# Cross network tower on one core: first-layer factor read from PSUM, last layers in the bank ring, four products in three float32r passes

## Chip, cores and metric

One core of a Trainium2 chip runs the whole program. The metric is the device time of one execution in microseconds (us); lower is better. The engines are TensorE (PE; its weight loads are shown as PEld), VectorE (DVE), ScalarE (ACT), GpSimd (POOL) and SyncE (SP).

## What is computed

1024 samples have 39 fields each; each field's id picks a row of 16 floats from its table. Three cross layers multiply the 39 looked-up rows with the layer's input, field by field and dimension by dimension, and mix all products with a matrix; the sums over the 16 dimensions go through a small network of three layers.

```python
x0 = e                          # (1024, 39, 16), gathered from the 39 tables
xk = e
for W in (f0, f1, f2):          # (39*39, 128), (128*39, 128), (128*39, 128)
    z = einsum('bfd,bgd->bfgd', x0, xk).reshape(b, f * g, d)
    xk = einsum('bpd,pm->bmd', z, W)
    outs.append(xk)
z = sum(concat(outs, axis=1), axis=-1)
h = maximum(concat([z, dense_ctx], axis=1) @ W_top1 + b_top1, 0)
h = maximum(h @ W_top2 + b_top2, 0)
y = h @ W_top3                  # (1024, 1)
```

## The kernel before

The 1024 samples are 8 **tiles** of 128, each of 4 **chunks** of 32, so 32 chunks (`ALL`). A chunk's 32 samples times 16 dimensions are 512 columns, one PSUM bank. Every engine runs the same program over chunks `g` and, in each, over 20 **slots** `u` (`SLOTS`): two halves of ten, the slot with `k = u % 10` covering four of the 39 fields (three for `k = 9`). Tables of constants at the top (`MULT_AT`, `L1_AT`, `SPLIT_LOW_AT`, ...) say in which slot an engine takes up which side job, so the order of each engine is written by hand. A slot of a tile, `ut`, counts 0 to 79 over its four chunks. "Chunk c" below is the chunk's place in its tile, 0 to 3.

**Second layer, the bulk.** In each slot `layer2` (PE, L479) fills two banks of a ring of `RING = 6` PSUM banks (`ps_ring`), each by three float32r matmuls of up to 512 columns (the value and the weight are each held as a high and a low part; low times low is left out). DVE multiplies a bank's four 128-column pieces with per-partition scalars of `x0t` and adds them into `acc` (L833, first ones L830) in slots with `k` in 1, 3, 4, 6, 8, 9. In `ON_ACT = (0, 2, 5, 7)` ACT multiplies them (L669), into `prod` for `k = 0` and else into `later` (two buffers), and POOL adds these (`fold`: L409, L413, L417, and L425 for `x2t`). `turns()` lists who takes the next bank; a user waits in `emptied` until the bank's user six turns before has been read.

**First layer, one chunk ahead.** SP loads the 39 rows three times over 117 partitions (`same`, x0) and seven arrangements of partners (`pairs[:, i]`). `front(n, i)` on DVE (L785) multiplies `pairs[:, i]` with `same` in place, for chunk `n = g + 2` in slots 6, 8, ..., 18 (`MULT_AT`); the first chunks have slots of their own (`FIRST_MULT_AT`). PE's `front` multiplies the seven products with `ws` into bank `ps_l1`, in slots 0, 2, ..., 12 (`L1_AT`) of chunk `n - 1`: five in float32 (L455, which the profile shows as two matmuls each), and those in `SPLIT = (2, 5)` in three float32r passes (L450). For a split one ACT first copies the high part `zh` (L647) and DVE subtracts for the low part `zl` (L810). ACT and DVE then take the result (L653, then L791 and L796 in slot 15, "take low").

**Third layer and the network of a tile,** during the next tile, all in a bank of their own, `ps_mlp`: `gram_of` (L488, in the ring) four times per chunk; then `tail`: the 39 products L499, three in each of the slots `ut` 15 to 27; the first layer (L515) in 31 to 34; the second (L524) in 38 and 39; the last (L534) in 43. ACT's `tail` reads between them. The last tile's tail runs at the end of the program.

POOL also starts the 320 gathers (L389): one per slot in chunk 0, ten per chunk later. `s_same_ps`, `s_zl`, `s_l1` and the like are semaphores.

```python
def front(n, i):                                    # DVE
    dve.wait_ge(s_pair[i], LAND * (n + 1))
    if i == 0:
        dve.wait_ge(s_same[n % 2], LAND * (n // 2 + 1))
    nc.vector.tensor_tensor(pairs[:, i, :], pairs[:, i, :], same[:, n % 2, :],
                            ALU.mult).then_inc(s_z1, 1)
```

Of the kernel before, what the change touches and what calls it, by code (L numbers as in the profile page):

```python
# [13 lines left out]
P = 128  # L14
# [51 lines left out]
FIRST_HIGH_AT = 16  # L66
FIRST_LOW_AT = 17
# [81 lines left out]


def build(nc, t_ids, t_first, t_table, t_ctx, t_wu, t_wl, t_w1, t_w2, t_top1, t_b1, t_top2, t_b2, t_top3,
          t_ident, t_mask, x0_dram, xt_dram, t_out):
    with ExitStack() as ctx:
# [57 lines left out]
        ps_mlp = bank("ps_mlp")  # L211
# [12 lines left out]
        s_pair = [sem(f"s_pair{i}") for i in range(PAIRS)]  # L224
        s_spread = sem("s_spread")
# [95 lines left out]
        def _(sp):  # L321
# [116 lines left out]
        def _(pe):  # L438
# [53 lines left out]
            def tail(t, ut):  # L492

                if L3_AT <= ut < L3_AT + FIELDS // L3_STEP:
                    if ut == L3_AT:
                        pe.wait_ge(s_gram, UNITS * CHUNKS * t)
                        wait(pe, s_yo, t - 1)
                    for f in range(L3_STEP * (ut - L3_AT), L3_STEP * (ut - L3_AT) + L3_STEP):
                        mm = nc.tensor.matmul(ps_mlp[:, 0:P], w2[:, f, :], gram[:, column(f), :],  # L499
# [3 lines left out]
                if ut in H1_AT:  # L503
                    m = H1_AT.index(ut)
                    if m == 0:
                        pe.wait_ge(s_sum3, t)
                        pe.wait_ge(s_sum2, t)
                        pe.wait_ge(s_sum1, t)
                        pe.wait_ge(s_ctx, LAND * t)
                    cols = slice(P * m, P * m + P)  # L510
                    for n, (w, x) in enumerate(((top1[:, 0, cols], sum1[:, :]),
                                                (top1[:, 1, cols], sum2[:, :]),
                                                (top1[:, 2, cols], sum3[:, :]),
                                                (top1c[:, cols], ctxt[:, :]))):
# [16 lines left out]
            def last_layer(t):
                pe.wait_ge(s_h2, t)
                for n in range(HID2 // P):
                    mm = nc.tensor.matmul(ps_mlp[:, 0:1], h2[:, n, :], top3[:, n:n + 1],  # L534
                                          start=(n == 0), stop=(n == HID2 // P - 1))
                mm.then_inc(s_y_ps, 1)
# [47 lines left out]
            for _ in range(WARM_UP):  # L584
                nc.tensor.matmul(ps_mlp[:, 0:P], ident[:, :], ident[:, :], start=True, stop=True)
# [3 lines left out]
            for g in range(ALL):  # L589
                t, c = g // CHUNKS, g % CHUNKS  # L590
                for u in range(SLOTS):
# [6 lines left out]
                    if t > 0:  # L598
                        if t == 1 and SLOTS * c + u == L3_AT:
# [8 lines left out]
        def _(act):  # L608
# [32 lines left out]
            def take_z_high(n, v):  # L641
                act.wait_ge(s_z1, PAIRS * n + SPLIT[v] + 1)
                e = split_turn(n, v) - Z_BUFS
                if e >= 0:
# [3 lines left out]
                               ).then_inc(s_zh, 1)  # L648

# [284 lines left out]
```

## Time and profile before

| | us |
|---|---|
| median of 3 runs | 1311.54 (1309.66 to 1312.22) |
| profiled execution, its own time | 1310.29 |
| its span, first to last instruction | 1308.5 |
| PE busy | 1263.3 (97%) |
| DVE busy | 1076.8 (82%) |
| POOL busy | 994.9 (76%) |
| ACT busy | 789.0 (60%) |
| chain that ended last | PE 83%, DVE 11%, issue 3%, DMA 2% |

A busy PE isn't PE at its peak: matmuls overlap, so what a matmul costs is read from the distance between starts, or from the pieces of the chain that ended last. Times of a stretch are given from the span's start.

### The profile page before, as it was taken

To read this page: it belongs to the slowest core of one execution; us is meant where nothing else is said; L and a number is where in the kernel's file an instruction comes from. 1 tells how busy PE (TensorE), PEld (TensorE's weight loads), DVE (VectorE), ACT (ScalarE), POOL (GpSimd) and SP (SyncE) were. 2 spreads that over 40 slices of the span, in tenths; PEclk is the share of its full clock that TensorE was granted. 3 is DMA by queue.
4 is the path that set the end of the run, shared out by engine and by line. 5 is a ranking of instruction groups with operands and counts; after the bars stand their busy time and mean duration, and the time that the engine had idled before them with its cause. 6 is when DMAs were issued, how large, how long until landed. Compare 5 with 4: busy or idle time off the path is not lost.

```text
span 1308.5 us, 20227 instructions
## 1 busy us (share of the span) xinstructions
PE 1263.3 (97%) x5676; PEld 981.4 (75%) x5676; DVE 1076.8 (82%) x3310; ACT 789.0 (60%) x2634; POOL 994.9 (76%) x708
## 2 busy tenths in 40 slices
PE   2898999999999999999999999999999999999998
PEld 2566777877778777887778877788777877778777
DVE  3799998789986898878997899878998789986883
ACT  1456666466655666556665566655666466655672
POOL 6889888768886788858886788867888768853563
PEclk9999999999999999999999999999999999999999
DMA  5443332123222332223222242222223133222000
GB/s 180 104 107 87 95 96 63 54 50 69 63 55 58 46 72 62 61 48 65 60 63 56 48 71 63 64 46 56 63 64 69 48 51 68 62 55 56 2 1 1
DMA packets 182087, 81.95 MB, mean 63 GB/s; under 512 B 139740, under 2 KB 151005, under 8 KB 181975
## 3 DMA queue, kind: packets, MB, share of 16 engines
q1 hardware_dynamic: 103518, 70.80, 21.5%
q10 hardware_dynamic: 68216, 7.29, 3.9%
q0 software_dynamic: 10240, 2.58, 2.5%
q8 instruction: 45, 0.74, 0.2%
q14 instruction: 68, 0.55, 0.1%
HBM read 74.12 MB, written 6.49 MB: 62 GB/s over the span
## 4 chain that ended last, share of the span: by engine, by line
PE 83%; DVE 11%; issue 3%; DMA 2%; POOL 1%; ACT 0%; SPq 0%; ACTq 0%; POOLq 0%; DVEq 0%
PE ps_ring L479 57%; PE ps_l L455 10%; DVE acc L833 8%; PE ps_mlp L499 5%; PE ps_ring L488 4%; PE ps_l L450 3%; PE ps_mlp L515 2%; PE ps_mlp L524 1%; DVE pairs L785 1%; DMA pairs<-x_dram 1%; DVE x1l L791 1%; POOL emb L389 1%; DVE sum_next L796 1%; PE ps_mlp L564 1%; DMA x_dram<-emb 0%
## 5 line engine op out<-in xcount | busy, mean ns | idle before, releaser
L833 DVE SCALAR_TENSOR_TENSOR acc<-ps_ring,x0t,acc 128x128 f32<-128x128 f32 x2816 | 768.6, 341 | 143.9 <-PE ps_ring L479 143.3
L409 POOL TENSOR_TENSOR prod<-prod,later 128x1024 f32<-128x1024 f32 x192 | 460.6, 2399 | 214.5 <-ACT later L669 212.8
L479 PE MATMUL ps_ring<-wh,x1h 128*128 128x512 f32 (+1 forms) x1280 | 588.2, 460 | 15.4 <-DVE acc L833 13.4
L669 ACT ACTIVATE later<-ps_ring,x0t 128x128 f32<-128x128 f32 x1536 | 418.5, 384 | 303.0 <-PE ps_ring L479 282.9
L479 PE MATMUL ps_ring<-wl,x1h 128*128 128x512 f32 (+1 forms) x1280 | 499.6, 390 | 0.0
L479 PE MATMUL ps_ring<-wh,x1l 128*128 128x512 f32 (+1 forms) x1280 | 497.6, 389 | 0.0
L389 POOL DMA_INDIRECT emb<-in_table,rows_of x320 | 334.3, 1045 | 66.9 <-issue 38.1
L479 PEld LDWEIGHTS ps_ring<-wh,x1h 128*128 128x128 f32 x1280 | 241.3, 188 | 107.0 <-issue 29.5
L479 PEld LDWEIGHTS ps_ring<-wl,x1h 128*128 128x128 f32 x1280 | 241.8, 189 | 70.7 <-issue 27.1
L479 PEld LDWEIGHTS ps_ring<-wh,x1l 128*128 128x128 f32 x1280 | 240.7, 188 | 52.4
L785 DVE TENSOR_TENSOR pairs<-pairs,same 117x512 f32<-117x512 f32 x224 | 216.7, 970 | 14.5 <-DMA pairs<-x_dram 14.5
L669 ACT ACTIVATE prod<-ps_ring,x0t 128x128 f32<-128x128 f32 x512 | 139.5, 383 | 132.5 <-PE ps_ring L479 132.5
L455 PE MATMUL ps_l<-pairs,ws 117*128 117x512 f32 x328 | 167.7, 594 | 0.7 <-DVE pairs L785 0.5
L679 ACT ACTIVATE diag<-x0t,mask 128x160 f32<-128x160 f32 x256 | 126.2, 635 | 3.1 <-ACT y L725 3.1
L413 POOL TENSOR_TENSOR prod<-prod 128x512 f32<-128x512 f32 x64 | 100.4, 1569 | 5.0
L488 PE MATMUL ps_ring<-diag,x2t 128*128 128x320 f32 x256 | 89.6, 432 | 1.2 <-POOL x2t L425 1.2
L499 PEld LDWEIGHTS ps_mlp<-gram,w 128*128 128x128 f32 x546 | 74.9, 191 | 16.0 <-issue 10.1
L830 DVE TENSOR_SCALAR acc<-ps_ring,x0t 128x128 f32<-128x128 f32 x128 | 44.0, 346 | 39.4 <-PE ps_ring L479 39.0
L455 PEld LDWEIGHTS ps_l<-pairs,ws 117*128 117x128 f32 x328 | 62.2, 190 | 18.1 <-DVE pairs L785 3.3
L499 PE MATMUL ps_mlp<-gram,w 128*128 128x128 f32 x546 | 75.5, 274 | 0.0
L691 ACT COPY gram<-ps_ring 128x320 f32<-128x320 f32 x128 | 59.3, 463 | 17.7 <-PE ps_ring L488 14.6
L488 PEld LDWEIGHTS ps_ring<-diag,x2t 128*128 128x128 f32 x256 | 48.0, 188 | 18.3 <-issue 6.9
(56 smaller groups left out, 552.9 us busy)
## 6 DMA issues: line engine op xcount, KB each, us to landing
pairs<-x_dram SPq DMA_DIRECT2D x221, 234.0 KB
same<-x_dram SPq DMA_DIRECT2D x32, 234.0 KB
emb<-in_table,rows_of POOLq DMA_INDIRECT x320
xt_dram<-spread ACTq DMA_DIRECT2D x32, 80.0 KB
x0t<-xt_dram SPq DMA_DIRECT2D x32, 80.0 KB, 3.2
gram<-in_w SPq DMA_DIRECT2D x3, 832.0 KB, 7.8
w<-in_w SPq DMA_DIRECT2D x13, 192.0 KB
x_dram<-emb ACTq DMA_DIRECT2D x32, 72.0 KB, 2.7
```

What stands on the lines that cost most here:

```text
L389: pool.indirect_dma_start(emb[0:m, n % AHEAD, k, :], None, t_table, bass.IndirectOffsetOnAxis(ap=rows_of[0:m, n, k:k + 1].bitcast(U32), ax ...
L409: nc.gpsimd.tensor_tensor(part, part, later[:, later_at(q, a), :, :], ALU.add).then_inc(s_fold, 1)
L413: nc.gpsimd.tensor_tensor(part[:, :, 0:2 * P], part[:, :, 0:2 * P], part[:, :, 2 * P:4 * P], ALU.add).then_inc(s_fold, 1)
L455: nc.tensor.matmul(ps_l1[:, :], ws[:, i, :], pairs[:, i, :], start=first, stop=last).then_inc(s_l1, 1)
L479: mm = nc.tensor.matmul(out, x[:, g % 2, P * s:P * s + P], w[:, cols], start=(m == 0), stop=(m == 2))
L488: nc.tensor.matmul(ring("gram", g, s)[:, 0:FC * UB], x2t[:, g % 2, s, :], diag[:, g % 2, s, :, :].rearrange("p f b -> p (f b)"), start=Tru ...
L499: mm = nc.tensor.matmul(ps_mlp[:, 0:P], w2[:, f, :], gram[:, column(f), :], start=(f == 0), stop=(f == FIELDS - 1))
L669: ins = nc.scalar.mul(to[:, i, P * n:P * n + P], ring("y", j, i)[:, P * n:P * n + P], x0t[:, g % 3, f % 4, 2 * h + i, f // 4:f // 4 + 1])
L679: ins = nc.scalar.mul(diag[:, g % 2, :, :, b].rearrange("p s (j k) -> p j s k", j=4), x0t[:, g % 3, :, :, :], mask[:, b:b + 1])
L691: nc.scalar.copy(gram[:, :, at:at + UB], ring("gram", g, s)[:, 0:FC * UB].rearrange("p (f b) -> p f b", b=UB)).then_inc(s_gram, 1)
L785: nc.vector.tensor_tensor(pairs[:, i, :], pairs[:, i, :], same[:, n % 2, :], ALU.mult).then_inc(s_z1, 1)
L833: nc.vector.scalar_tensor_tensor(to, src, x0, to, ALU.mult, ALU.add).then_inc(s_acc, 1)
```

## The change

Three things are changed together.

1. ACT copies `same` of chunk n into a PSUM bank, `ps_same` (slot 4, `SAME_AT`; the first ones in `FIRST_SAME_AT`), and from chunk 1 on DVE's `front` takes x0 from there, so that only one of its tensors lies in SBUF. SP may load the next `same` after ACT's copy.
2. That bank was `ps_mlp`. The tail's four results take turns in the ring instead (`MLP_AT`, `mlp`), those of the last tile in `ps_l1`. The 39 third-layer products stand in two slots, 20 in `ut` 17 and 19 in 18, the first network layer in 22, the second in 26, the last in 30.
3. `SPLIT` is (1, 3, 5, 6): four products of a chunk in three float32r passes. High parts are made in slots 17 (one chunk earlier), 1, 5, 7; low parts in 20 (slot 0 of the next chunk), 4, 8, 10; PE takes these four in slots 2, 6, 10, 12. There are three buffers for `zh` and `zl`.

```diff
-SPLIT = (2, 5)
+SPLIT = (1, 3, 5, 6)
-SPLIT_HIGH_AT = (17, 4)
-SPLIT_LOW_AT = (21, 7)
+SPLIT_HIGH_AT = (17, 1, 5, 7)
+SPLIT_LOW_AT = (20, 4, 8, 10)
-Z_BUFS = 2
+Z_BUFS = 3
+SAME_FROM = 1
+SAME_AT = 4
+FIRST_SAME_AT = (2, 12, 25)
-L3_AT = 15
-L3_STEP = 3
-SUM3_AT = 29
-H1_AT = (31, 32, 33, 34)
-RELU1_AT = 36
-H2_AT = (38, 39)
-RELU2_AT = 41
-Y_AT = 43
-OUT_AT = 45
+L3_AT = (17, 18)
+L3_STEP = 20
+SUM3_AT = 19
+H1_AT = 22
+RELU1_AT = 23
+H2_AT = 26
+RELU2_AT = 26
+Y_AT = 30
+OUT_AT = 31
+MLP_AT = {L3_AT[0]: "l3", H1_AT: "h1", H2_AT: "h2", Y_AT: "out"}
...
+            ut = SLOTS * (g % CHUNKS) + u
+            if g >= CHUNKS and ut in MLP_AT:
+                order.append((MLP_AT[ut], g // CHUNKS))
...
-        ps_mlp = bank("ps_mlp")
+        ps_same = bank("ps_same")
...
+        def mlp(what, t):
+            return ring(what, t) if t < TILES else ps_l1
...
-                wait(sp, s_z1, PAIRS * (n - 1))
+                wait(sp, s_z1, PAIRS * min(n - 1, SAME_FROM))
+                wait(sp, s_same_ps, n - 1 - SAME_FROM)
...
+            def take_same(n):
+                act.wait_ge(s_same[n % 2], LAND * (n // 2 + 1))
+                act.wait_ge(s_z1, PAIRS * n)
+                nc.scalar.copy(ps_same[0:ROWS, :], same[:, n % 2, :]).then_inc(s_same_ps, 1)
...
-                if i == 0:
+                if n < SAME_FROM:
                     dve.wait_ge(s_same[n % 2], LAND * (n // 2 + 1))
-                nc.vector.tensor_tensor(pairs[:, i, :], pairs[:, i, :], same[:, n % 2, :],
-                                        ALU.mult).then_inc(s_z1, 1)
+                    x0 = same[:, n % 2, :]
+                else:
+                    dve.wait_ge(s_same_ps, n - SAME_FROM + 1)
+                    x0 = ps_same[0:ROWS, :]
+                nc.vector.tensor_tensor(pairs[:, i, :], x0, pairs[:, i, :], ALU.mult
+                                        ).then_inc(s_z1, 1)
```

The order of DVE over slots 19 of one chunk to 11 of the next, before (L785 is `front`, L810 `zl`; x8 is one slot of products, x6 one with three fields):

```order
L833 SCALAR_TENSOR_TENSOR acc<-ps_ring,x0t,acc 128x128 x6
L830 TENSOR_SCALAR acc<-ps_ring,x0t 128x128 x2
L833 SCALAR_TENSOR_TENSOR acc<-ps_ring,x0t,acc 128x128 x6
L810 TENSOR_TENSOR zl<-pairs,zh 117x512
L833 SCALAR_TENSOR_TENSOR acc<-ps_ring,x0t,acc 128x128 x24
L785 TENSOR_TENSOR pairs<-pairs,same 117x512
L810 TENSOR_TENSOR zl<-pairs,zh 117x512
L833 SCALAR_TENSOR_TENSOR acc<-ps_ring,x0t,acc 128x128 x8
L785 TENSOR_TENSOR pairs<-pairs,same 117x512
L833 SCALAR_TENSOR_TENSOR acc<-ps_ring,x0t,acc 128x128 x6
L785 TENSOR_TENSOR pairs<-pairs,same 117x512
```

And the same stretch of the change (L823 is `front`, L848 `zl`):

```order
L871 SCALAR_TENSOR_TENSOR acc<-ps_ring,x0t,acc 128x128 x6
L848 TENSOR_TENSOR zl<-pairs,zh 117x512
L868 TENSOR_SCALAR acc<-ps_ring,x0t 128x128 x2
L871 SCALAR_TENSOR_TENSOR acc<-ps_ring,x0t,acc 128x128 x22
L848 TENSOR_TENSOR zl<-pairs,zh 117x512
L871 SCALAR_TENSOR_TENSOR acc<-ps_ring,x0t,acc 128x128 x8
L823 TENSOR_TENSOR pairs<-ps_same,pairs 117x512
L871 SCALAR_TENSOR_TENSOR acc<-ps_ring,x0t,acc 128x128 x8
L848 TENSOR_TENSOR zl<-pairs,zh 117x512
L823 TENSOR_TENSOR pairs<-ps_same,pairs 117x512
L871 SCALAR_TENSOR_TENSOR acc<-ps_ring,x0t,acc 128x128 x6
L848 TENSOR_TENSOR zl<-pairs,zh 117x512
```

One low part stood behind slot 1 and one behind slot 7; now one stands ahead of slot 1, one behind slot 4, one behind slot 8 and one behind slot 9.

PE where the third layer of a tile is taken up, before, slots `ut` 15 and 16 (L479 is `layer2`, L499 the third-layer products):

```order
L499 MATMUL ps_mlp<-gram,w 128x128 x3
L479 MATMUL ps_ring<-wh,x1h 128x512
L479 MATMUL ps_ring<-wl,x1h 128x512
L479 MATMUL ps_ring<-wh,x1l 128x512
L479 MATMUL ps_ring<-wh,x1h 128x512
L479 MATMUL ps_ring<-wl,x1h 128x512
L479 MATMUL ps_ring<-wh,x1l 128x512
L499 MATMUL ps_mlp<-gram,w 128x128 x3
```

And in the change, slots `ut` 17 and 18 (L505 is `layer2`, L526 the third-layer products):

```order
L505 MATMUL ps_ring<-wl,x1h 128x512
L505 MATMUL ps_ring<-wh,x1l 128x512
L526 MATMUL ps_ring<-gram,w 128x128 x20
L505 MATMUL ps_ring<-wh,x1h 128x512
L505 MATMUL ps_ring<-wl,x1h 128x512
L505 MATMUL ps_ring<-wh,x1l 128x512
L505 MATMUL ps_ring<-wh,x1h 128x512
L505 MATMUL ps_ring<-wl,x1h 128x512
L505 MATMUL ps_ring<-wh,x1l 128x512
L526 MATMUL ps_ring<-gram,w 128x128 x19
```

The 39 products have moved from behind 13 slots to behind two, and the slots after these have none.

## Rows read from the trace of the kernel before

**Rows 1.** The page, TensorE's granted clock in 40 slices (9 is 90% or more).

```profile
PEclk9999999999999999999999999999999999999999
```

**Rows 2.** Chain that ended last, merged: a chunk with c = 3, start, us, what.

```profile
634.04 2.79 PE ps_ring L479 x12
636.83 0.70 PE ps_l L450 x3
...
640.33 0.86 PE ps_l L455 x2
...
642.58 0.54 PE ps_ring L488 x2
...
659.94 1.82 DVE acc L833 x7
```

**Rows 3.** The same chain, pieces of a tail: three L499 products, a three-field slot, later layers.

```profile
700.35 0.67 PE ps_mlp L499 x6
701.02 1.06 PE ps_ring L479 x6
...
262.98 0.89 PE ps_mlp L515 x8
...
285.29 0.34 PE ps_mlp L534 x4
```

**Rows 4.** Windows cut at the chunks: stretch: us, then busy of PE, PEld, DVE, ACT, POOL.

```profile
38.90:79.00 40.10, 35.57 (x135) 25.92 (x135) 35.98 (x93) 23.17 (x78) 34.40 (x28) 0.96 0.54 122
79.00:120.80 41.80, 36.54 (x144) 26.27 (x145) 41.80 (x112) 24.11 (x80) 38.69 (x28) 1.00 0.36 90
...
820.80:859.40 38.60, 38.60 (x176) 30.19 (x175) 33.87 (x108) 24.21 (x81) 32.50 (x24) 1.00 0.26 60
859.40:905.20 45.80, 45.80 (x242) 37.60 (x242) 33.29 (x104) 25.14 (x85) 30.27 (x22) 1.00 0.22 50
905.20:941.70 36.50, 36.23 (x151) 27.36 (x150) 32.37 (x101) 24.63 (x83) 30.11 (x23) 1.00 0.28 59
941.70:977.70 36.00, 35.73 (x147) 26.88 (x146) 33.17 (x106) 24.00 (x80) 31.35 (x23) 1.00 0.29 70
```

**Rows 5.** By line, durations in ns min/median/max; then the page's group (busy, mean).

```profile
L810 DVE TENSOR_TENSOR zl<-pairs,zh x60: 673/679/1352, 88.9 to 1234.0; 117x512 fp32r<-117x512 f32 x60
L791 DVE TENSOR_TENSOR x1l<-ps_l,x1h x32: 677/683/691, 38.1 to 1249.9; 128x512 fp32r<-128x512 f32 x32
L647 ACT CAST zh<-pairs x60: 620/687/739, 78.3 to 1226.7; 117x512 fp32r<-117x512 f32 x60
...
L785 DVE TENSOR_TENSOR pairs<-pairs,same 117x512 f32<-117x512 f32 x224 | 216.7, 970 | 14.5 <-DMA pairs<-x_dram 14.5
```

**Rows 6.** DVE, then POOL, then PE in the same stretch, slots 8 to 13 of a c = 2 chunk.

```profile
610.43 0.96 DVE L785 TENSOR_TENSOR pairs<-pairs,same 117x512 f32<-117x512 f32 x1
...
617.53 0.35 DVE L833 SCALAR_TENSOR_TENSOR acc<-ps_ring,x0t,acc 128x128 f32<-128x128 f32 x1 [0.45 <-PE ps_ring L479]
...
608.44 2.39 POOL L409 TENSOR_TENSOR prod<-prod,later 128x1024 f32<-128x1024 f32 x1
610.91 1.64 POOL L413 TENSOR_TENSOR prod<-prod 128x512 f32<-128x512 f32 x1
...
611.73 0.40 PE L450 MATMUL ps_l<-zh,wsh 117*128 117x512 f32 x1
```

**Rows 7.** DVE, POOL and PE, slots 3 to 6 of a c = 3 chunk.

```profile
635.47 3.97 DVE L833 SCALAR_TENSOR_TENSOR acc<-ps_ring,x0t,acc 128x128 f32<-128x128 f32 x15 [0.35 <-PE ps_ring L479]
...
636.43 2.41 POOL L409 TENSOR_TENSOR prod<-prod,later 128x1024 f32<-128x1024 f32 x1
...
640.16 1.02 PE L455 MATMUL ps_l<-pairs,ws 117*128 117x512 f32 x2
```

**Rows 8.** ACT in slot 17 of chunk 1, and POOL just ahead of it.

```profile
115.40 2.18 ACT L669 ACTIVATE later<-ps_ring,x0t 128x128 f32<-128x128 f32 x8 [1.96 <-POOL prod L409]
...
112.96 2.40 POOL L409 TENSOR_TENSOR prod<-prod,later 128x1024 f32<-128x1024 f32 x1
```

More of the change, by code:

```diff
@@ L100, in mults_at, with same_at @@
         early.append((n, MULT_AT.index(u)))
+    return early
+def same_at(g, u):
+    early = [n + SAME_FROM for n, at in enumerate(FIRST_SAME_AT) if at == SLOTS * g + u]
+    n = g + 2
+    if SAME_FROM + len(FIRST_SAME_AT) <= n < ALL and u == SAME_AT:
+        early.append(n)
     return early
@@ L145, in turns @@
                 order.append(("gram", g - 1, gram_at(g % CHUNKS).index(u)))
+            ut = SLOTS * (g % CHUNKS) + u
+            if g >= CHUNKS and ut in MLP_AT:
+                order.append((MLP_AT[ut], g // CHUNKS))
     order += [("gram", ALL - 1, s) for s in range(2)]
-    order += [("h1", m) for m in range(HID1 // P)]
+    order += [("last", m) for m in range(HID1 // P)]
     return order + [("gram", ALL - 1, s) for s in range(2, UNITS)]
@@ L312, in through @@
                 return s_gram, UNITS * what[1] + what[2] + 1
+            if what[0] in MLP_AT.values():
+                return {"l3": s_sum3, "h1": s_h1, "h2": s_h2, "out": s_yo}[what[0]], what[1]
             q, k = place(what[1])
@@ new lines, in tail, with second_layer @@
+                if ut == H2_AT:
+                    second_layer(t)
+                if ut == Y_AT:
+                    pe.wait_ge(s_h2, t)
+                    emptied("out", t)
+                    for n in range(HID2 // P):
+                        mm = nc.tensor.matmul(mlp("out", t)[:, 0:1], h2[:, n, :], top3[:, n:n + 1],
+                                              start=(n == 0), stop=(n == HID2 // P - 1))
+                    mm.then_inc(s_y_ps, 1)
+            def second_layer(t):
+                pe.wait_ge(s_h1, t)
+                if t < TILES:
+                    emptied("h2", t)
+                for m in range(HID2 // P):
@@ L531, in last_layer @@
[L531 to L536, printed above, removed]
+                mm.then_inc(s_h2_ps, 1)
             def first_of_h1(m):
                 cols = slice(P * m, P * m + P)
-                emptied("h1", m)
+                emptied("last", m)
@@ L551, in more_of_h1 @@
                 cols = slice(P * m, P * m + P)
-                return nc.tensor.matmul(ring("h1", m)[:, 0:P], top1[:, k, cols], x[:, :],
+                return nc.tensor.matmul(ring("last", m)[:, 0:P], top1[:, k, cols], x[:, :],
                                         start=False, stop=(k == 2))
@@ L573, in last_tail @@
                 mm.then_inc(s_h1_ps, 1)
-                for ut in range(H2_AT[0], H2_AT[-1] + 1):
-                    tail(t, ut)
+                second_layer(t)
                 pe.wait_ge(s_h2, t)
                 for n in range(HID2 // P):
-                    mm = nc.tensor.matmul(ps_mlp[0:1, 0:P], top3[:, n:n + 1], h2[:, n, :],
+                    mm = nc.tensor.matmul(mlp("out", t)[0:1, 0:P], top3[:, n:n + 1], h2[:, n, :],
                                           start=(n == 0), stop=(n == HID2 // P - 1))
```

78 lines of the change are left out of this document (37 added, 41 removed).

## The prediction

> **What bounds the kernel now.** I read the page first, then the chain that ended last, then windows cut at the chunks, then the four engines side by side inside single chunks. PE is busy 97% of the span at full granted clock [rows 1] and carries 83% of the chain, so PE's own work is the first term. The chain prices it [rows 2, 3]: a full slot of the second layer 1.40 us (2.79 for two), a slot with three fields 1.06, a float32 product of the first layer 0.86, a split one (three passes) 0.70, a `gram_of` 0.54, three third-layer products 0.67, four products of the first network layer 0.89, the last layer 0.34. A chunk without tail work is then 18 x 1.40 + 2 x 1.06 + 5 x 0.86 + 2 x 0.70 + 4 x 0.54 = 35.2 us. The windows [rows 4] say how much of a chunk isn't this: c = 0 has five slots with third-layer products (35.2 + 3.4 = 38.6, measured 38.6: no stall); c = 1 has eight of them and 24 products of the network (35.2 + 5.4 + 5.3 = 45.9, measured 45.8: no stall); c = 2 has the last layer (35.5, measured 36.5: 1.0 of stall); c = 3 has nothing (measured 36.0: 0.8 of stall). The stall of c = 2 and 3 stands in slots 18 and 19: the chain runs there through DVE, from the products of slot 13 over x1l and the sums to the products of slot 16 [rows 2], since DVE has three multiplications and the take of the low part there while PE has little else than slots of 1.40. Tail work in slots 15 to 19 hides it, which is why c = 0 and 1 have none. Chunks 0 and 1 are different: 40.1 and 41.8 us, DVE busy 41.80 of 41.80 in the second [rows 4].
>
> **Why DVE's multiplication is long.** It takes 970 ns in the mean, its neighbours with the same 512 columns 679 and 683 [rows 5]. The rows side by side show why [rows 6]: the one that starts at 610.43 finds POOL in an addition until 608.44 + 2.39 = 610.83 and ends at 611.39, 0.56 later. DVE waits out the POOL addition. With x0 in PSUM it has one SBUF tensor, like the products on `acc` (L833), whose rows don't grow under POOL's additions.
>
> **The change, part by part.**
>
> *Four splits.* Each float32 product turned into three passes saves PE 0.86 - 0.70 = 0.16 us [rows 2]. Two more per chunk, in 29 chunks from chunk 2 on, where PE is the bound: 29 x 0.32 = **-9.3 us**.
>
> *Low parts on DVE.* Two more `zl` at 0.68 [rows 5], and these still have two SBUF tensors: behind slots 8 and 9 they stand where the multiplications waited for POOL, and take that wait over. What a chunk's seven multiplications give back, 7 x 0.29 = 2.0 us, is taken by 2 x 0.68 and by the waits, about 1 us. So DVE's total stays near 33 us of 36, and the relief doesn't reach slots 13 to 16, whose multiplications hardly waited. In slots 8 to 13 DVE gets two `zl` more, 1.3 us. It has for that 0.45 + 0.35 of idle at slot 13 (the first of it in rows 6; the second is that a bank's fill is 0.70 behind the other's) and the `zl` of slot 7 that went away, 0.6. I take +0.5 us in all.
>
> *Whether PE waits for a low part.* PE takes `zl` two slots behind DVE's slot for it, before three. Slot 4 to 6 is the tightest: DVE's products of slots 3 and 4 end at 639.44, so `zl` would end near 640.04, and PE took that product at 640.16, POOL's addition being over at 638.84 [rows 7]. The margin is 0.1. Slot 8 to 10: the lock ends at 610.83, so `zl` ends at 611.4 and PE wants it at 611.73 - 0.16 [rows 6]; margin 0.2. I price both at zero. From below a longer wait can't be excluded; it is a rival.
>
> *ACT* gets two more casts (0.69 each) and a copy into PSUM of 0.6 to 0.7 (between L647's 687 ns and the shorter L653) per chunk: 24.0 busy of 36.0 becomes 26 [rows 4, 5]. Each comes two slots or more ahead of its user. Nothing on the path. SP's load of `same` is released earlier; POOL's order is untouched.
>
> *The tail in the ring.* PE's work is the same: three products cost 0.67 wherever they stand. But chunk c = 1 loses its cover: its slots 11 to 19 have no tail work any more, and it should show the stall of c = 3, 0.8 us, in 7 tiles: **+5.6 us**. In c = 0 the two blocks of 20 x 0.223 = 4.5 us stand ahead of slot 19 and cover its stall as before. ACT's readings have 3 to 4 slots each where PE waits, and a ring bank for each of them costs DVE half a slot of lead in c = 0 and 1 only.
>
> *Chunks 0 and 1.* They hold 4.9 + 6.6 us of stall (40.1 - 33.4, the first chunk having no `gram_of`; 41.8 - 35.2). DVE is relieved there by more than this. But POOL is as good as full, 38.69 of 41.80 in chunk 1 [rows 4] with pauses of 0.2 to 0.3 us between its own instructions for the rest, and ACT waits for it. At 115.40 ACT starts slot 37 (slot 17 of chunk 1) on the end of the addition of 112.96 [rows 8]. PE's first bank of chunk 2 takes the bank that ACT reads first there, so chunk 2 can't begin ahead of 115.40 + 1.0 = 116.4. The second bank frees 1 us later; I take 117.0, against 120.8 now: **-3.8 us**. Bounds: 0 if POOL holds everything, -11.5 if it holds nothing.
>
> Sum: -9.3 + 0.5 + 5.6 - 3.8 = **-7.0 us**. Against the profiled execution's own 1310.29 that is 1303.3. The median of the runs is 1311.54, 1.25 above that execution, so I forecast **1304.5**.
>
> **A rule against the change.** A DVE instruction with one tensor in PSUM takes 683 ns, one with both in SBUF 679 [rows 5]: no price for PSUM. The Trainium skill ("VectorE: DVE Perf Modes", the section on the trn2 errata) gives a VectorE instruction a fixed 58 cycles with an SBUF source and 120 with one in PSUM, which would be 65 ns more for each of 217 multiplications. By that page, an estimate: one or two of them on the stalled path, 0.1 us in some 21 chunks, +2 us, 1306.5. The trace doesn't bear it out.
>
> **The rivals.**
>
> A, *slower: the low parts are late.* `zl` still waits out POOL. The margin behind slot 8 rests on DVE slipping in between POOL's L409 (to 610.83) and L413 (from 610.91 for 1.64) [rows 6]. If DVE comes 0.4 us later than now against POOL, it queues behind L413, `zl` ends at 612.55 + 0.56 = 613.1, and PE, which wants it at 611.6, stands 1.5 us. In two chunks of a tile (c = 2 and 3; 14 in all) that is +21: 1325.5. The same for L409 behind slot 4, up to 2.3 us, +32. It decides from a shift of 0.4 us in the first place and 0.1 in the second; everything below costs nothing. For it: small margins, and DVE does more in slots 8 and 9. Against it: POOL hangs on ACT, ACT on PE, so all keep in step, and DVE waits for PE in slots 8 and 11. The point at which it eats the gain is 7 us over 22 chunks, 0.3 us each.
>
> B, *faster: the stall goes too.* If DVE's relief (slot 18 gives 0.4 back) or the ring's new order takes the stall of 0.8 away in all of c = 1, 2 and 3 and POOL lets the first two chunks go: -9.3 - 14 x 0.9 - 11.5 would be -33; half of either, which is what I can imagine, gives -9.3 - 6 - 4 = -19, 1292.5. The Trainium skill's rule ("SBUF — State Buffer", Who interferes with whom) is that the shared port is an exclusive lock which whoever starts first holds, so POOL would gain as well where DVE held it. In this trace POOL's L409 take 2.39 to 2.41 wherever a row stands here, so I see no wait of POOL to win.
>
> C, *nothing.* PE gets faster by 0.32 a chunk, but the stalled path of slots 13 to 18 is DVE's, so where DVE is late already the saving is given back in full; with +5.6 for c = 1 the sum is within 2.6 us of zero, 1311.5. For it: DVE is busy 33.2 of 36.0. Against it: DVE still waits for PE just ahead of slot 13 [rows 6], so the stall moves with PE.
>
> That the change doesn't do what it says: x0 does come from PSUM for chunks 1 to 31 in the order shown, and the fourfold split too; I leave that no chance of its own.
>
> **How the numbers follow.** Forecast 0.46 (1300 to 1308), B 0.18, C 0.14, A 0.22. A measurement here can tell about 0.2%, 2.6 us, from no change. Faster: forecast and B, less a little of the forecast's upper end: 0.62. Same: 0.15. Slower: A and what of C goes over: 0.23. The range takes half of A's case and B down to its middle: **1291 to 1319**.
>
> **What the profile of the changed kernel would show.** The multiplication (L823) at 680 to 690 ns with no long ones; if it stays near 970, the lock isn't the cause. Chunks of c = 2 and 3 at 35.7 to 35.9, c = 1 at 35.2 - 0.3 + 5.7 + 0.8 = 41.4, c = 0 at 43.6. `zl` at a mean of 0.9 to 1.0 us, and PE waiting for it nowhere; waits of PE on DVE's `zl` of 1 us or more would be A. Chunk 2 starting at 117; with 113 or less POOL didn't hold it. I am wrong most cheaply in the 0.8 of c = 1, most dearly in the low parts' margins.

## The result

The changed kernel takes **1302.6 us** in the median (1302.24 to 1305.16, 5 runs), the kernel before 1309.72 on the same chip. The ratio is 0.9947, 95% interval 0.9936 to 0.9959: 0.5% faster, by 7.1 us, where 7.0 were forecast (the interval spans 5.4 to 8.4 us). The profiled execution took 1302.6 us, its span 1300.6.

The page of the changed kernel, engines, and the granted clock:

```profile
PE 1256.4 (97%) x5736; PEld 990.0 (76%) x5736; DVE 1063.4 (82%) x3372; ACT 837.2 (64%) x2727; POOL 979.6 (75%) x708
...
PEclk9999999999999999999999999999999999999999
```

PE has 7 us less to do, DVE 13 less, ACT 48 more. None of that adds up to a cause; the chunks do. Windows cut at chunks 0 and 1 and at the four chunks of one tile, as in [rows 4] (us, then busy time of PE, PEld, DVE, ACT, POOL, then the granted clock as a share of full speed, the DMA share and GB/s):

```profile
38.50:74.70 36.20, 34.24 (x135) 24.75 (x135) 29.95 (x95) 22.93 (x79) 30.61 (x27) 1.00 0.58 130
74.70:114.80 40.10, 37.02 (x147) 26.76 (x148) 36.62 (x116) 26.51 (x88) 36.60 (x28) 1.00 0.39 99
813.80:857.60 43.80, 43.78 (x225) 35.93 (x224) 35.24 (x110) 26.00 (x85) 34.56 (x26) 1.00 0.24 53
857.60:899.10 41.50, 41.23 (x200) 33.05 (x200) 31.13 (x102) 27.30 (x90) 26.46 (x19) 1.00 0.35 53
899.10:934.70 35.60, 35.33 (x147) 27.15 (x146) 32.73 (x106) 25.54 (x83) 30.61 (x23) 1.00 0.32 68
934.70:970.40 35.70, 35.43 (x149) 27.26 (x148) 33.16 (x108) 25.53 (x83) 30.72 (x23) 1.00 0.30 63
```

A tile takes 156.6 us where it took 156.9: c = 2 and 3 are 0.9 and 0.3 shorter (c = 2 had the last layer's 0.34), and c = 0 and 1, 84.4 before, now take 85.3. Chunks 0 and 1 took 81.9 and take 76.3. So most of the 7 us come from the start and little from the steady part: chunk 2 starts 6.0 us earlier (114.8 instead of 120.8), and chunks 2 to 30 give 1.8. The sum had the two parts near each other, 3.8 and 3.2.

One difference in chunk 0 is none of the three changes by itself. Before, PE stood 3.17 us there for DVE, and for the next 3.4 us its granted clock was half of full speed, the 1.2 GHz level:

```profile
53.00 0.77 PE L479 MATMUL ps_ring<-wh,x1h 128*128 128x512 f32 x1 [3.17 <-DVE acc L833]
52.90:56.30 3.40, 3.30 (x7) 2.48 (x8) 3.40 (x11) 1.51 (x6) 3.07 (x3) 0.50 0.07 10
```

That is the 0.96 of chunk 0 in [rows 4]; a digit of the 40 slices is too coarse to show it. The changed kernel has 1.00 in all of its chunks. DVE was busy through this whole stretch, and the kernel before took 1308.92 us in the one of 13 executions (those beside e9 and e10) whose mean clock was 1.0, against a mean of 1309.74 (1308.04 to 1310.49) in the eight at 0.997. So the clock is worth about 1 us of the start, an estimate from that one execution.

The multiplication (L823, from PSUM now), the low part (L848) and POOL's second addition, by line, ns min/median/max:

```profile
L823 DVE TENSOR_TENSOR pairs<-ps_same,pairs x217: 669/681/692, 45.7 to 1213.1; 117x512 f32<-117x512 f32 x109
L848 DVE TENSOR_TENSOR zl<-pairs,zh x120: 673/685/1840, 79.2 to 1232.8; 117x512 fp32r<-117x512 f32 x120
L439 POOL TENSOR_TENSOR prod<-prod x64: 1267/1295/1645, 62.0 to 1278.7; 128x512 f32<-128x512 f32 x64
```

The 970 ns of [rows 5] are gone, all 217 lie within 23 ns. The low part, still with two tensors in SBUF, has the long ones now (829 ns in the mean). The third row comes back below.

The chain of work that ended last, over chunk 1:

```profile
79.90 2.17 ACT later L701 x8
82.08 2.41 POOL prod L435
84.56 1.29 POOL prod L439
...
108.63 2.42 POOL prod L435
111.07 0.45 ACT later L701 x2
...
113.25 0.51 ACT zh L674
113.76 0.33 ACT gram L723
114.13 1.96 PE ps_ring L505 x8
```

From 82 to 111 us the chain, which ran through DVE before, runs through POOL without a break, and then over ACT into chunk 2. This is the wait of [rows 8] in its new place: ACT at 111.07 instead of 115.40. In chunk 0 the chain runs through DMA, DVE and PE, not through POOL.

### The profile page after: what moved, and what is told of

Read it like the earlier page. It is cut to its first block, busy times and chain, and to the rows that moved or that the text cites. A ratio compares the mean times of both kernels' runs of the same rounds, so it can differ in the third digit from the quotient of the medians.

```text
span 1300.6 us, 20799 instructions
## 1 busy us (share of the span) xinstructions
PE 1256.4 (97%) x5736; PEld 990.0 (76%) x5736; DVE 1063.4 (82%) x3372; ACT 837.2 (64%) x2727; POOL 979.6 (75%) x708
## 4 chain that ended last, share of the span: by engine, by line
PE 79%; DVE 12%; POOL 3%; issue 2%; ACT 1%; DMA 1%; ACTq 0%; SPq 0%; POOLq 0%; DVEq 0%
PE ps_ring L505 54%; DVE acc L871 9%; PE ps_l L481 6%; PE ps_l L476 6%; PE ps_ring L526 5%; PE ps_ring L514 3%; PE ps_ring L542 2%; POOL emb L415 2%; POOL prod L435 1%; DVE x1l L829 1%; ACT later L701 1%; PE ps_ring L562 1%; DVE sum_next L834 1%; DMA pairs<-x_dram 1%; PE ps_l L592 1%
## 5 line engine op out<-in xcount | busy, mean ns | idle before, releaser
L435 POOL TENSOR_TENSOR prod<-prod,later 128x1024 f32<-128x1024 f32 x192 | 460.4, 2398 | 187.6 <-ACT later L701 185.2
L505 PE MATMUL ps_ring<-wh,x1h 128*128 128x512 f32 (+1 forms) x1280 | 572.2, 447 | 12.4 <-DVE acc L871 7.8
L505 PE MATMUL ps_ring<-wl,x1h 128*128 128x512 f32 (+1 forms) x1280 | 499.1, 390 | 0.0
L505 PE MATMUL ps_ring<-wh,x1l 128*128 128x512 f32 (+1 forms) x1280 | 497.4, 389 | 0.0
L415 POOL DMA_INDIRECT emb<-in_table,rows_of x320 | 328.1, 1025 | 66.8 <-issue 39.9
L505 PEld LDWEIGHTS ps_ring<-wh,x1h 128*128 128x128 f32 x1280 | 240.5, 188 | 108.3 <-DVE acc L871 24.0
L505 PEld LDWEIGHTS ps_ring<-wl,x1h 128*128 128x128 f32 x1280 | 241.2, 188 | 70.0 <-issue 21.2
L505 PEld LDWEIGHTS ps_ring<-wh,x1l 128*128 128x128 f32 x1280 | 240.6, 188 | 52.5
L823 DVE TENSOR_TENSOR pairs<-ps_same,pairs 117x512 f32<-117x512 f32 x217 | 147.6, 681 | 2.3 <-DMA pairs<-x_dram 2.3
L481 PE MATMUL ps_l<-pairs,ws 117*128 117x512 f32 x208 | 105.4, 592 | 1.5 <-DVE pairs L823 1.5
L848 DVE TENSOR_TENSOR zl<-pairs,zh 117x512 fp32r<-117x512 f32 x120 | 99.5, 829 | 0.0
L439 POOL TENSOR_TENSOR prod<-prod 128x512 f32<-128x512 f32 x64 | 92.5, 1445 | 5.0
L674 ACT CAST zh<-pairs 117x512 fp32r<-117x512 f32 x120 | 80.0, 666 | 1.2 <-DVE pairs L823 1.2
L451 POOL TENSOR_TENSOR x2t<-prod,acc 128x256 f32<-128x256 f32 x64 | 51.5, 805 | 37.2 <-DVE acc L871 35.2
L526 PEld LDWEIGHTS ps_ring<-gram,w 128*128 128x128 f32 x546 | 63.1, 192 | 1.2
L526 PE MATMUL ps_ring<-gram,w 128*128 128x128 f32 x546 | 63.2, 275 | 0.0
```

Of the source, the lines that this page charges most:

```text
L415: pool.indirect_dma_start(emb[0:m, n % AHEAD, k, :], None, t_table, bass.IndirectOffsetOnAxis(ap=rows_of[0:m, n, k:k + 1].bitcast(U32), ax ...
L435: nc.gpsimd.tensor_tensor(part, part, later[:, later_at(q, a), :, :], ALU.add).then_inc(s_fold, 1)
L439: nc.gpsimd.tensor_tensor(part[:, :, 0:2 * P], part[:, :, 0:2 * P], part[:, :, 2 * P:4 * P], ALU.add).then_inc(s_fold, 1)
L481: nc.tensor.matmul(ps_l1[:, :], ws[:, i, :], pairs[:, i, :], start=first, stop=last).then_inc(s_l1, 1)
L505: mm = nc.tensor.matmul(out, x[:, g % 2, P * s:P * s + P], w[:, cols], start=(m == 0), stop=(m == 2))
L526: mm = nc.tensor.matmul(mlp("l3", t)[:, 0:P], w2[:, f, :], gram[:, column(f), :], start=(f == 0), stop=(f == FIELDS - 1))
```

## The experiments

All are edits of the changed kernel; a ratio is to the kernel before, run on the same chip. The theory under test is the prediction's sum: the splits give 0.32 us per chunk; the tail's new place uncovers a stall of 0.8 in c = 1; DVE's relief reaches the path in chunks 0 and 1 only; POOL holds chunks 0 and 1; the low parts come just in time.

**Two splits instead of four (e1).**

```diff
-SPLIT = (1, 3, 5, 6)
-SPLIT_HIGH_AT = (17, 1, 5, 7)
-SPLIT_LOW_AT = (20, 4, 8, 10)
-Z_BUFS = 3
+SPLIT = (2, 5)
+SPLIT_HIGH_AT = (17, 4)
+SPLIT_LOW_AT = (21, 7)
+Z_BUFS = 2
```

> The changed kernel with the two old splits and their old slots, x0 in PSUM and the tail in the ring kept. My theory: PE does 0.32 us more in each chunk and nothing hides it, so a chunk of c = 3 takes 35.9 to 36.0 instead of 35.6 and the kernel 9 us more than the changed one: 1311 to 1312, where the kernel before is. Rival (the two added low parts on DVE and two added casts on ACT eat what the passes save): 1301 to 1305, chunks of c = 3 within 0.1 of 35.6.

1312.3 us, ratio 1.0018 (1.0009 to 1.0027): 9.3 us above the changed kernel by the ratios. A chunk of c = 3:

```profile
941.40:977.40 36.00, 35.73 (x147) 26.89 (x146) 31.76 (x106) 24.50 (x81) 29.96 (x23) 1.00 0.31 68
```

36.0 again. The saving of the passes reaches the end in full. And PE's chunk is the same 36.0 as in the kernel before [rows 4], though DVE is busy 1.4 us less in it: with two splits DVE's relief does nothing for such a chunk. What it gives there it gives in the start: chunk 2 begins at 114.4, not at 120.8.

**x0 from SBUF, four splits kept (e2).**

```diff
-                wait(sp, s_z1, PAIRS * min(n - 1, SAME_FROM))
+                wait(sp, s_z1, PAIRS * (n - 1))
...
-                    x0 = ps_same[0:ROWS, :]
+                    x0 = same[:, n % 2, :]
```

> The changed kernel with DVE's multiplication reading x0 from SBUF again (ACT's copy into PSUM stays and is only waited for). My theory: the multiplication is back near 900 to 970 ns in the mean, but its relief lay ahead of slot 13, where DVE waits for PE; the chunks of c = 2 and 3 get longer by 0 to 0.4 us, chunks 0 and 1 by 3 to 6 in all, the kernel takes 1306 to 1316. Rival (without the relief DVE can't carry four low parts, they come late): a chunk of c = 3 is longer by 1 us or more and the kernel takes 1325 or more.

1333.17 us, ratio 1.0176 (1.0163 to 1.0189). My expectation failed, and the rival's numbers came true, though not its reason: it is not a low part that comes late. A chunk of c = 3 takes 36.7, 1.0 more than the changed kernel's:

```profile
960.50:997.20 36.70, 35.64 (x148) 27.07 (x147) 35.23 (x108) 25.57 (x83) 32.66 (x23) 1.00 0.30 64
```

DVE and POOL side by side in slots 8 and 9 of that chunk:

```profile
978.78 1.13 DVE L848 TENSOR_TENSOR zl<-pairs,zh 117x512 fp32r<-117x512 f32 x1
979.82 1.78 DVE L823 TENSOR_TENSOR pairs<-same,pairs 117x512 f32<-117x512 f32 x1
...
976.95 2.40 POOL L435 TENSOR_TENSOR prod<-prod,later 128x1024 f32<-128x1024 f32 x1
979.42 1.63 POOL L439 TENSOR_TENSOR prod<-prod 128x512 f32<-128x512 f32 x1
...
983.33 1.76 POOL L451 TENSOR_TENSOR x2t<-prod,acc 128x256 f32<-128x256 f32 x1
```

The low part waits for L435 (over at 979.35), gets in before L439, and the multiplication behind it then waits for L439 (over at 981.05) and ends at 981.60. DVE is late for slot 9, and PE stands in slot 11 for a bank (0.78 us of idle before its next matmul at 982.95, "DVE acc"). Before, only one DVE instruction stood there, and it waited for one addition.

**Slot 8 alone (e9, e10).** Is it that one place, or the sum of DVE's waits? In e9 only product 1, multiplied in slot 8, takes x0 from PSUM; in e10 only that one takes it from SBUF.

```diff
-                    x0 = ps_same[0:ROWS, :]
+                    x0 = ps_same[0:ROWS, :] if i == 1 else same[:, n % 2, :]
```

> The changed kernel with x0 from SBUF for six of the seven multiplications and from PSUM for that of slot 8 alone. My theory, formed on the run with all seven from SBUF (there, in each chunk, the low part behind slot 8 waits for one POOL addition and the multiplication behind it for the next, 1.8 us, and PE stands 1.0 us in slot 11): the place decides, so the chunk of c = 3 is back at 35.6 to 35.8 and the kernel, chunks 0 and 1 still slow, takes 1306 to 1312. Rival (it is the sum of all waits): c = 3 stays at 36.3 or more, 1322 or more.

> The mirror of it: the changed kernel with only the multiplication of slot 8 from SBUF, six from PSUM. My theory: this one operand brings most of the 1.0 us per chunk back, c = 3 at 36.4 to 36.7, the kernel at 1322 to 1330. Rival (the sum of all waits): c = 3 at 35.6 to 35.9, 1303 to 1310.

e9: 1308.84 us, ratio 0.9992 (0.9982 to 1.0002). e10: 1330.54, ratio 1.0158 (1.0141 to 1.0175). The multiplications of e10 by line:

```profile
L823 DVE TENSOR_TENSOR pairs<-ps_same,pairs x186: 672/679/692, 45.8 to 1239.9; 117x512 f32<-117x512 f32 x186
L823 DVE TENSOR_TENSOR pairs<-same,pairs x38: 681/1775/3244, 30.2 to 1221.0; 117x512 f32<-117x512 f32 x38
```

And a chunk of c = 3, first in e9, then in e10:

```profile
939.90:975.50 35.60, 35.33 (x147) 27.05 (x147) 34.07 (x108) 25.52 (x83) 31.99 (x23) 1.00 0.31 68
956.10:992.50 36.40, 35.63 (x148) 27.12 (x147) 33.90 (x107) 25.57 (x83) 30.70 (x23) 1.00 0.28 62
```

One operand in 31 instructions, which then take 1.8 us in the median, makes the kernel 28 us slower; all seven make it 30. Six of seven from SBUF cost 6 us, and those in chunks 0 and 1: chunk 2 begins at 120.5 there, at 114.8 in the changed kernel, and c = 3 stays at 35.6. So the place decides, and the rival (the sum of the waits) is out as the main cause. The parts don't add here either: chunk 2 begins at 120.7 in e10 too, so the 6 us of the start come back by either edit alone and are in both numbers, and in a chunk of c = 3 slot 8 alone gives 0.7 to 0.8 of the 1.0; the other six, which cost nothing there alone, give the rest on top of it.

**x0 from SBUF and two splits (e8),** the fourth corner: only the tail in the ring is left, and ACT's copy, which is still made. The edits are those of e1 and e2 together.

> The changed kernel with x0 read from SBUF and the two old splits: of the three changes only the tail in the ring is left (and ACT's copy, only waited for). With the other three corners (both, either one) it shows whether the relief of DVE and the splits add up. Theory (they depend on each other: alone, the relief reaches the path only in chunks 0 and 1): chunks of c = 3 take 35.9 to 36.0 as with two splits and x0 in PSUM, chunks 0 and 1 are 5 to 7 us longer in all, the kernel takes 1316 to 1319. Rival (the relief is worth as much here as with four splits): 1330 or more.

1316.64 us, ratio 1.0051 (1.0035 to 1.0067). The four corners, as ratios to the kernel before:

| | two splits | four splits |
|---|---|---|
| x0 from SBUF | 1.0051 | 1.0176 |
| x0 from PSUM | 1.0018 | 0.9947 |

The tail in the ring costs 0.51%, 6.7 us (4.6 to 8.8 by the interval). The relief gives 0.33% (4.3 us) with two splits and 2.29% (30 us) with four. The splits cost 1.25% (16 us) without it and give 0.71% (9.3 us) with it. Each of these differences is good to 2 or 3 us.

**A low part one slot later (e5).**

```diff
-SPLIT_LOW_AT = (20, 4, 8, 10)
+SPLIT_LOW_AT = (20, 4, 9, 10)
```

> The changed kernel with one low part made a slot later: that of product 5 behind slot 9 instead of 8, PE taking it in slot 10 as before. My theory (these low parts come just in time, the margin is a few tenths of a us): it ends some 2 us after PE wants it, PE stands 1.5 to 2 us in slot 10 of every chunk from 2 on, the kernel takes 1345 to 1362. Rival (PE's lead over DVE elsewhere absorbs it): less than 0.3 us a chunk, 1303 to 1311.

1352.71 us, ratio 1.0325 (1.031 to 1.034). The waits of two chunks (total, times, longest):

```profile
PEld ps_l L476 <- DVE zl L848: 4.1, 2, 2.0
PE ps_l L476 <- DVE zl L848: 3.2, 2, 1.6
```

One instruction one slot later costs 50 us (against the changed kernel), as expected. PE's lead absorbs nothing of it: the low part has to be there within the two slots.

**The second layer in slot 38 (e3).**

```diff
-H2_AT = 26
-RELU2_AT = 26
-Y_AT = 30
-OUT_AT = 31
+H2_AT = 38
+RELU2_AT = 38
+Y_AT = 43
+OUT_AT = 45
```

> The changed kernel with the second network layer in slot 38 of the tile again (slot 18 of c = 1), the last one in 43. My theory (the stall of slots 18 and 19 is DVE being late there, and any PE work just ahead of it covers it): the chunk of c = 1 loses 0.8 us of its 41.5 less the last layer's 0.34 that moves to c = 2, 7 tiles, so 5 us less than the changed kernel: 1297 to 1298. Rival (the stall in c = 1 is one of the ring, where the tail's results hold banks): no less than 1302.

1312.53 us, ratio 1.0019 (1.0011 to 1.0028), where 1297 was expected. Windows of c = 1 and 2, and the wait in c = 2:

```profile
863.10:903.90 40.80, 40.54 (x197) 32.67 (x196) 32.67 (x106) 27.35 (x89) 28.01 (x20) 1.00 0.26 57
903.90:941.80 37.90, 36.13 (x152) 27.61 (x151) 31.41 (x102) 25.82 (x84) 29.21 (x22) 1.00 0.30 60
```

```profile
PE ps_ring L505 <- ACT y L757: 1.5, 1, 1.5
```

c = 1 fell from 41.5 to 40.8, where 40.4 would have been the whole stall and the last layer's move, and that is less of a cover than it looks. By the distances between the starts of the slots, 0.6 of it went from slot 10, where the last layer had stood, and some 0.2 from slots 18 and 19. The second layer stands behind slot 18's own banks here, so PE still waited for DVE inside slot 18, ahead of the cover (0.26 us of idle, "DVE acc"). And c = 2 rose by 2.3. The last layer's result takes a ring bank in slot 43, and ACT copies it in slot 45, behind that slot's own products; PE needs the bank in slot 46 and stands. The two edits were one: the run says that a cover behind slot 18 hides little, and that a ring bank must be read within a slot or two. Neither was in my expectation.

**A cover for each chunk (e4).**

```diff
-H1_AT = 22
-RELU1_AT = 23
-H2_AT = 26
-RELU2_AT = 26
-Y_AT = 30
-OUT_AT = 31
+H1_AT = 37
+RELU1_AT = 38
+H2_AT = 57
+RELU2_AT = 57
+Y_AT = 77
+OUT_AT = 78
```

> The changed kernel with the first network layer in slot 37 of the tile, the second in 57, the last in 77, so that c = 1, 2 and 3 each have tail work ahead of slot 18. My theory: c = 1 takes 38.6 (34.9 + 3.6), c = 2 36.7 (34.9 + 1.8), c = 3 35.6 to 35.8, against 41.5, 35.6, 35.6: 1.7 to 2.0 us less per tile, 12 to 14 in all, 1289 to 1291. Rival (the tail's waits on ACT cost what they cover, or the late DVE shows up elsewhere in the chunk): 1298 or more, the stalls turning up in slots 0 to 10.

1291.54 us, ratio 0.9858 (0.9843 to 0.9872), 0.5 above what was expected and far from the rival's 1298. The four chunks of a tile:

```profile
807.10:851.00 43.90, 43.87 (x227) 36.03 (x226) 35.15 (x111) 26.03 (x85) 33.83 (x26) 1.00 0.34 53
851.00:889.40 38.40, 38.40 (x180) 30.88 (x179) 30.95 (x100) 26.66 (x87) 29.18 (x21) 1.00 0.28 60
889.40:926.00 36.60, 36.60 (x163) 29.08 (x163) 32.53 (x107) 26.05 (x85) 28.96 (x21) 1.00 0.29 64
926.00:962.20 36.20, 35.58 (x153) 27.81 (x152) 33.05 (x108) 25.59 (x84) 30.19 (x23) 1.00 0.30 64
```

In c = 1 and 2 PE's busy time equals the window: a block of tail work between slots 17 and 18 does hide the stall, all of it (c = 1 was expected at 38.6), where one behind slot 18 did not in e3, and moving it costs nothing elsewhere. c = 3 takes 36.2 where 35.6 to 35.8 was expected; it had only the last layer's 0.34 as a cover, and its waits are

```profile
PE ps_ring L505 <- DVE acc L871: 0.6, 1, 0.6
```

So DVE is still late there, and 0.34 doesn't cover it.

**The gathers spread over the start (e6).** From slot 10 of chunk 0 on POOL starts one gather per two slots instead of one per slot, so five fewer in chunk 0; all later ones stand half a chunk later, in the same order.

```diff
-                if g == 0:
-                    gather(AHEAD - 1 + u // GATHERS, u % GATHERS)
-                elif g + AHEAD < ALL and u % 2 == 0:
-                    gather(g + AHEAD, u // 2)
+                if g == 0 and u < GATHERS:
+                    gather(AHEAD - 1, u)
+                elif u % 2 == 0:
+                    turn = (SLOTS * g + u - GATHERS) // 2
+                    if AHEAD + turn // GATHERS < ALL:
+                        gather(AHEAD + turn // GATHERS, turn % GATHERS)
```

> The changed kernel with POOL's gathers of chunk 4 and later spread, one in every second slot from slot 10 of chunk 0 on, so that POOL has 15 in chunk 0 instead of 20. My theory (POOL's queue holds the first two chunks): chunk 2 begins 3 to 5 us earlier than at 114.8, the later chunks are unchanged, the kernel takes 1298 to 1300. Rival (the stall there is DVE's, the chain runs through POOL only because it is busy): chunk 2 begins within 1 us of 114.8, the kernel takes 1302 to 1303.

1301.0 us, ratio 0.9927 (0.9914 to 0.9939). Chunks 0 and 1:

```profile
38.70:74.20 35.50, 34.20 (x134) 24.75 (x134) 29.68 (x95) 24.11 (x82) 30.70 (x26) 1.00 0.59 131
74.20:112.60 38.40, 36.61 (x146) 26.78 (x147) 37.39 (x115) 25.61 (x84) 34.43 (x25) 1.00 0.40 100
```

Chunk 2 begins at 112.6 instead of 114.8, where 3 to 5 us were expected: POOL did hold the start, but a relief of some 5 us in it gives back 2.2. Then the next one holds: DVE is busy 37.39 of 38.40 in chunk 1, and the longest waits of ACT there are for PE and DVE (2.1 and 1.9 us), for POOL one of 1.2. Half confirmed.

**Covers and spread gathers together (e7).** The best of what the runs point to: the first network layer in two halves, in c = 1 and 2, the second and last layer in c = 3, and the gathers of e6. With `H1_AT` a pair, each half takes a bank of its own.

```diff
-CTX_AT = 40
+CTX_AT = 60
...
-H1_AT = 22
-RELU1_AT = 23
-H2_AT = 26
-RELU2_AT = 26
-Y_AT = 30
-OUT_AT = 31
+H1_AT = (37, 57)
+RELU1_AT = (38, 58)
+H2_AT = 77
+RELU2_AT = 77
+Y_AT = 79
+OUT_AT = 79
```

> The changed kernel with the gathers of e6 and the tail spread to cover the stall of slot 18 in three chunks: half of the first network layer in slot 37 of the tile, half in 57, the second layer in 77, the last in 79. My theory: c = 1 and 2 take 36.6 to 36.8 each, c = 3 37.0, so a tile 154.1 instead of the 155.1 of the run with the layers in 37, 57 and 77: 1281 to 1285 with the gathers. Rival (a new wait for the ring bank of the last layer, as in the run with the second layer in 38): c = 0 longer by 1 us or more in slots 0 to 4, 1288 or more.

**1282.84 us** (1282.32 to 1283.39), ratio 0.979 (0.9778 to 0.9803), as expected: better than both kernels.

```profile
801.10:845.00 43.90, 43.88 (x226) 36.04 (x226) 34.93 (x110) 26.25 (x86) 33.32 (x25) 1.00 0.36 53
845.00:881.70 36.70, 36.70 (x165) 29.17 (x164) 31.04 (x101) 26.09 (x85) 27.53 (x19) 1.00 0.27 63
881.70:918.30 36.60, 36.60 (x164) 29.08 (x163) 32.53 (x106) 26.11 (x85) 30.50 (x23) 1.00 0.29 63
918.30:955.30 37.00, 37.00 (x168) 29.49 (x167) 33.80 (x109) 26.09 (x85) 30.80 (x24) 1.00 0.28 63
```

Of the tile's 154.2 us PE is busy in 154.18. The steady part has no wait of PE left that the profile shows; less time there would need less work of PE, or the same work closer together. The tail's move, which cost 6.7 us in the changed kernel, costs no stall once its blocks are spread.

## Why the prediction was right

The total was met within 2 us, and its two largest terms hold when they are tried alone. That the difference came out at 7.1 against 7.0 is luck: the start gave some 2 us more than its term and the steady part 1.4 less, and one reason, on which no term of the sum hung, was wrong.

- *Splits, -9.3 us.* Measured 0.71%, 9.3 us, by e1 against the changed kernel, both with x0 in PSUM. Right, but only with x0 in PSUM; see below. (This is net of what the low parts cost, for which the sum had +0.5.)
- *The stall of c = 1, +5.6 us.* The corner with the tail's move alone (e8) costs 6.7, with an interval that holds 5.6. c = 1 came at 41.5 as forecast (41.4), and e4 gives the stall back as soon as a cover stands ahead of slot 18. c = 0 had been said to be covered, and it is: it came at 43.8 (forecast 43.6), PE waits for nobody in its window and the chain over it is PE's alone. What its 0.2 are made of no run shows. Right in mechanism and, within what can be told, in size.
- *Chunks 0 and 1, -3.8 us.* They and what precedes them gave 6.0. This is the term that was mis-sized. In chunk 1 POOL is what the chain runs through, as said, but two steps of the term were off, in opposite directions. "Chunk 2 can't begin ahead of 116.4" took POOL's own timeline as fixed; but the addition ACT waits for there ends 4.3 us earlier (111.07, not 115.40), as chunk 1 starts 4.3 earlier (74.7, not 79.0) and POOL's own instructions became shorter. And from that point to chunk 2 the sum had 1.6 us; it took 3.7, since the chain runs on over ACT's products, a cast and the copy of `gram` before PE has its bank. POOL's instructions over chunks 0 and 1, before, then changed (the window of before holds one gather fewer):

```profile
L389 POOL DMA_INDIRECT emb<-in_table,rows_of x34 | 38.0, 1117 | 8.3 <-issue 6.6 <-POOL prod L409 1.3
L413 POOL TENSOR_TENSOR prod<-prod 128x512 f32<-128x512 f32 x3 | 4.9, 1618 | 0.2
...
L415 POOL DMA_INDIRECT emb<-in_table,rows_of x35 | 34.1, 974 | 8.6 <-issue 6.9 <-POOL prod L435 1.3
L439 POOL TENSOR_TENSOR prod<-prod 128x512 f32<-128x512 f32 x3 | 3.9, 1296 | 0.2
```

So the three additions of 128x512 give 1.0 us, and the gathers, at 0.14 us each, nearly 5. The longest gather before stood beside two DVE instructions that each read two SBUF tensors:

```profile
88.94 2.03 POOL L389 DMA_INDIRECT emb<-in_table,rows_of  x1
88.86 0.67 DVE L810 TENSOR_TENSOR zl<-pairs,zh 117x512 fp32r<-117x512 f32 x1
89.46 0.68 DVE L785 TENSOR_TENSOR pairs<-pairs,same 117x512 f32<-117x512 f32 x1
```

- *Low parts, +0.5 us; their margins.* The margins are as thin as said: e5 spends one slot and loses 50 us. "PE waiting for it nowhere" is nearly so: PE waits for `zl` twice in the whole run, 0.3 us in chunk 1 and 0.8 in chunk 2, and never after. The mean of `zl` came at 829 ns where 0.9 to 1.0 was forecast.
- *"The relief doesn't reach slots 13 to 16."* The reading drawn from this, that x0 in PSUM gives the steady part nothing, failed, though the total doesn't show it. It holds with two splits (c = 3 at 36.0 in e1, as before, and 35.9 in e8) and is false with four: x0 back in SBUF costs 30 us (e2), 1.0 us in each chunk of c = 3, and the stall stands in slot 11, not in 13 to 18. I had priced the low part and the multiplication behind slot 8 singly, each with one POOL addition to wait out. With both in SBUF the first waits for one addition and the second for the next, 1.8 us. By e9 and e10 most of the 30 us hang on that one place. The splits without the PSUM operand would have been slower than before (1.0176): the parts of this change aren't a sum, and mine was one.
- *Chunks 2 to 30* gave less than forecast (1.8 us instead of 3.2). Most of the difference is the 0.2 of c = 0 in seven tiles. The start made up for it.

Slips in the working that the forecast doesn't rest on: chunk 0's stall is 40.1 - 33.4 = 6.7, not 4.9, so the bound "if POOL holds nothing" is -13.3 and not -11.5, and rival B's full case 2 us larger. And PE was at full granted clock in all but 3.4 us of the kernel before, as shown above, not throughout.

The rule on PSUM operands: the multiplication from PSUM takes 681 ns in the median, the low part with both tensors in SBUF 679 where it is mostly free [rows 5]. No 65 ns; the 2 us were rightly left out.

The rivals. A (slower) names the right danger: e5 is such a case, at 1.8 us in slot 10 of a chunk of c = 3, and e2 and e10 are its like, where the multiplication is late and not the low part. In the kernel as changed it occurs once, behind slot 4 of chunk 2 as A has it: the low part waits out a POOL addition, and PE stands.

```profile
124.86 2.40 POOL L435 TENSOR_TENSOR prod<-prod,later 128x1024 f32<-128x1024 f32 x1
125.99 1.84 DVE L848 TENSOR_TENSOR zl<-pairs,zh 117x512 fp32r<-117x512 f32 x1
127.88 0.50 PE L476 MATMUL ps_l<-zh,wsh 117*128 117x512 f32 x1 [0.76 <-DVE zl L848]
```

Chunk 2 takes 36.7 us, later chunks of c = 2 35.6. B (faster) assumed that POOL lets the start go and that the stall goes too. In part the first came true, but not the second. There I wrote that I saw no wait of POOL to win. That was wrong, and the rows stood in the profile before, for the gathers (up to 2032 ns, 958 in the median) and for the second addition (L413, now L439):

```profile
L413 POOL TENSOR_TENSOR prod<-prod x64: 1266/1624/1642, 62.7 to 1286.5; 128x512 f32<-128x512 f32 x64
```

The larger L409 is 2.40 in both, and I had looked at that one alone. The Trainium skill ("SBUF — State Buffer", Who interferes with whom) says that the lock is held by whoever issues first, and that a VectorE instruction with at most one SBUF input, outside its 2-port modes, doesn't contend for it. The traces agree on both counts: with DVE's operand in PSUM the mean of these 64 additions fell from 1569 to 1445 ns, and 30 of them, each beside a low part, still take 1.6 us; in e1, with half as many low parts, the mean is 1291. C (nothing) is out.

What stays open: how the 2.2 us over the forecast in the start divide between POOL's shorter instructions, DVE's own relief (chunk 0, where the chain doesn't run through POOL, gave 3.9 us and chunk 1 1.7) and the granted clock. No run here gave one of these alone; e6 shows only that less work for POOL moves chunk 2. Nor was the 0.2 in c = 0 tried by itself, and why the other six multiplications cost 0.3 us a chunk in e2 and nothing in e9 was not followed up.

## What to carry to other kernels

A wait on a shared port should be priced at each place where it stands, with what is queued behind it: two instructions of one engine that each want the port can wait for two successive instructions of the other, and one place alone cost 28 us here, nearly as much as all seven. Where an engine stalls in every chunk behind a late neighbour, side work that may stand anywhere belongs just ahead of the stall, spread so that every chunk has a piece; one slot too late it hid some 0.2 us of 0.8. And when an edit shortens one engine's lock, read all of the other engine's rows for long ones, its DMA issues too, before calling its timeline fixed.

## What the runs showed of the hardware

- The lock between DVE and POOL costs both sides. A POOL addition of 128x512 takes 1295 ns in the median when DVE reads x0 from PSUM, 1624 when from SBUF; in e2 it is 1624 again. It has two values rather than a spread, some 1.28 us free and 1.63 beside a DVE instruction with two SBUF tensors.
- POOL's gathers grow too: 1117 ns in the mean over chunks 0 and 1 before, up to 2.03 us beside two such DVE instructions, and 974 with x0 in PSUM. Free ones take some 0.95.
- A POOL addition of 128x256, 750 ns in the median of the changed kernel, takes up to 1.78 us in e2, where DVE runs two instructions with two SBUF tensors beside it.
- Two DVE instructions of that kind one behind the other waited for two POOL additions, 1.13 and 1.78 us (e2), against 0.68 each when free.
- A ring bank read two slots late costs the engine that fills the ring 1.5 us at once (e3), though the bank's own content is wanted by nobody soon.
